# Moving the output adds and the sums of x from VectorE to GpSimd in an LSTM-RNN kernel

### What does this kernel compute?

```python
# L0: LSTM
xz = jnp.einsum('ntd,dk->ntk', x, Wx) + b
def step(carry, xz_t):
    prev_h, prev_c = carry
    z = xz_t + prev_h @ Wh
    ai, af, ao, ag = jnp.split(z, 4, axis=1)
    ...
    next_c = f * prev_c + i * g
    next_h = o * jnp.tanh(next_c)
# L1: RNN
xw = jnp.einsum('ntd,dh->nth', x, Wx) + b
def step(h_prev, xw_t):
    h_next = jnp.tanh(xw_t + h_prev @ Wh)
...
x = x + _L0_cond_ref(x, cond_1024, L0_cond_Wx, L0_cond_Wh, L0_cond_b)
x = x + _L1_cond_ref(x, cond_1024, L1_cond_Wx, L1_cond_Wh, L1_cond_b)
```

### Which lines change?

GpSimd gets `rnn_out` for all blocks but the last, and the four sums of x of `sums_of_x`, with waits for what they read. VectorE keeps the outputs of the last block, in a function renamed `last_rnn_out`. The diff, cut:

```diff
@@ GpSimd
+            def rnn_out(r):
+                pool.wait_ge(rnn_tanh_ready, r + 1)
+                here = y1[r // BT % YB][:, place(r), :, :]
+                nc.gpsimd.tensor_tensor(here, here, rnn_z[:, :, :], ALU.add).then_inc(out_summed, 1)
+
+            def sums_of_x(b):
+
+                pool.wait_ge(x_loaded[b % XB], 16 * (b // XB + 1))
+                first, second = xT[b % XB][:, 0:KH, :], xT[b % XB][:, KH:C, :]
+                sums = {i: x_sums[:, :, i - S3, :] for i in (S1, S2, S3, S4)}
+                done = 4 * (b - DIRECT)
+                if b == DIRECT:
+
+                    pool.wait_ge(t_lo_ready, 2 * T_PIECES)
+                else:
+
+                    pool.wait_ge(x_lo_ready, parts_of_x(b))
+                nc.gpsimd.tensor_tensor(sums[S1], first[:, :, SECOND], second[:, :, SECOND],
+                                        ALU.add).then_inc(x_summed, 1)
+                nc.gpsimd.tensor_tensor(sums[S3], first[:, :, FIRST], first[:, :, SECOND],
+                                        ALU.subtract).then_inc(x_summed, 1)
+                pool.wait_ge(x_summed, done + 1)
+                nc.gpsimd.tensor_tensor(sums[S2], sums[S1], first[:, :, FIRST],
+                                        ALU.subtract).then_inc(x_summed, 1)
+                pool.wait_ge(x_summed, done + 3)
+                nc.gpsimd.tensor_tensor(sums[S4], second[:, :, FIRST], sums[S2],
+                                        ALU.subtract).then_inc(x_summed, 1)
...
-                if k.load_x and not k.prologue:
-                    max_of_x(k.b + 2)
+                for s in range(BT):
+                    if (k.rnn_before if s == 0 else k.rnn) and not k.last:
+                        rnn_out(k.early_rnn_step(s))
+                    if s == 0 and k.load_x and not k.prologue:
+                        max_of_x(k.b + 2)
+                    if s == (3 if k.b + 2 == DIRECT else 2) and k.load_x and k.b + 2 >= DIRECT:
+                        sums_of_x(k.b + 2)
@@ VectorE
-            def sums_of_x(b):
...
                 if middle:
-                    rnn_out(r)
+                    last_rnn_out(r)
                 dve.wait_ge(y_hi_ready, t + 1)
                 nc.vector.scalar_tensor_tensor(
                     y1_parts[k.parity][1][:, :, here], y1[k.b % YB][:, s, :, :], scale_xy[k.b % 3][:, 1:2],
                     y1_parts[k.parity][0][:, :, here], ALU.mult, ALU.subtract).then_inc(y_lo_ready, 1)
-                if rnn_step:
-                    rnn_out(r)
...
-                    if k.load_x and k.b + 2 >= DIRECT and s == (3 if k.b + 2 == DIRECT else 2):
-                        sums_of_x(k.b + 2)
```

More of the change, by code:

```diff
@@ L972, in rnn_lower, with last_rnn_out @@
                                                ALU.subtract).then_inc(rnn_ready, 1)
-            def rnn_out(r):
+            def last_rnn_out(r):
                 here = y1[r // BT % YB][:, place(r), :, :]
```

### What does the profiler show before the change?

The page is one execution under the profiler, slowest core; times in us unless marked ns, Lnnn a source line. Parts: engine busy times, 40 slices in busy tenths (PEclk is TensorE's granted clock), DMA queues, the critical chain, the costliest instruction groups (busy, mean ns, idle before and its releaser), DMA issues.

```text
span 1699.9 us, 70861 instructions
## 1 busy us (share of the span) xinstructions
PE 1653.5 (97%) x32336; PEld 1623.6 (96%) x32336; DVE 1395.3 (82%) x2952; ACT 868.6 (51%) x2116; POOL 18.8 (1%) x42
## 2 busy tenths in 40 slices
PE   4899999999999999999999999999999999999996
PEld 3789999999999999999999999999999999999996
DVE  7888888888888888888888888888888888888877
ACT  4554545555545545545545555555545545544543
POOL 0000000000000000000000000000000000000000
PEclk9999999999999999999999999999999999999999
DMA  7102100000000000000000000000000000000000
GB/s 255 59 14 76 40 15 27 28 28 15 28 15 27 28 28 15 27 15 27 28 28 15 27 16 27 28 27 15 26 17 27 28 27 15 17 26 27 15 15 27
DMA packets 17261, 52.92 MB, mean 31 GB/s; under 512 B 1472, under 2 KB 1600, under 8 KB 16960
## 3 DMA queue, kind: packets, MB, share of 16 engines
q1 hardware_dynamic: 16816, 48.25, 7.8%
q10 hardware_dynamic: 144, 0.13, 0.0%
HBM read 31.60 MB, written 16.78 MB: 28 GB/s over the span
## 4 chain that ended last, share of the span: by engine, by line
PE 91%; DVE 5%; ACT 1%; issue 1%; DMA 0%; POOL 0%; DVEq 0%; POOLq 0%
PE ps_proj L1109 13%; PE ps_proj L1086 12%; PE ps_ig L1097 10%; PE ps_fo L1097 9%; PE ps_ig L1109 9%; PE ps_diff L1109 9%; PE ps_fo L1098 5%; PE ps_ig L1098 5%; PE ps_rnn L1097 5%; PE ps_fo L1101 3%; PE ps_ig L1101 3%; PE ps_rnn L1098 2%; PE ps_fo L1100 2%; PE ps_ig L1100 2%; PE ps_rnn L1101 2%
## 5 line engine op out<-in xcount | busy, mean ns | idle before, releaser
L1097 PE MATMUL ps_ig<-h_parts,wh_hi 128*128 128x128 f16 x3072 | 356.0, 220 | 6.4 <-DVE wh_lo L705 3.9
L1097 PE MATMUL ps_fo<-h_parts,wh_hi 128*128 128x128 f16 x3072 | 354.5, 220 | 0.0
L1098 PE MATMUL ps_ig<-h_parts,wh_lo 128*128 128x64 f16 x3072 | 352.4, 193 | 0.0
L1098 PE MATMUL ps_fo<-h_parts,wh_lo 128*128 128x64 f16 x3072 | 351.1, 193 | 0.0
L1097 PEld LDWEIGHTS ps_ig<-h_parts,wh_hi 128*128 128x128 f16 x3072 | 288.4, 98 | 8.0 <-issue 5.7
L1097 PEld LDWEIGHTS ps_fo<-h_parts,wh_hi 128*128 128x128 f16 x3072 | 287.5, 98 | 0.1
L1098 PEld LDWEIGHTS ps_ig<-h_parts,wh_lo 128*128 128x128 f16 x3072 | 274.4, 98 | 0.0
L1098 PEld LDWEIGHTS ps_fo<-h_parts,wh_lo 128*128 128x128 f16 x3072 | 273.6, 98 | 0.0
L579 ACT ACTIVATE z_ig<-z_ig 128x256 f32<-128x256 f32 x128 | 53.3, 417 | 414.5 <-DVE z_ig L834 414.5
L1101 PE MATMUL ps_ig<-h_parts,wh_hi 128*128 128x128 f16 x1024 | 225.7, 220 | 0.0
L1101 PE MATMUL ps_fo<-h_parts,wh_hi 128*128 128x128 f16 x1024 | 225.3, 220 | 0.0
(11 more groups left out here) (164 smaller groups left out, 5433.4 us busy)
## 6 DMA issues: line engine op xcount, KB each, us to landing
xT<-in_x SPq DMA_DIRECT2D x32, 512.0 KB, 3.5
out<-arena SPq DMA_DIRECT2D x32, 512.0 KB, 2.7
arena<-in_Wx SPq DMA_DIRECT2D x5, 1024.0 KB, 8.5
arena<-in_Wh SPq DMA_DIRECT2D x5, 1024.0 KB, 13.8
spare<-in_Wx SPq DMA_DIRECT2D x8, 512.0 KB, 5.2
spare<-in_h ACTq DMA_DIRECT2D x1, 128.0 KB, 4.1
bias<-in_biases SPq DMA_DIRECT2D x1, 10.0 KB, 11.7
```

Source lines behind the costliest of these rows:

```text
L1097: nc.tensor.matmul(whole, hi, both, start=(k == 0), stop=False)
L1098: nc.tensor.matmul(first, lo, upper, start=False, stop=False)
```

### How long did it take before?

| what | value |
|---|---|
| time, median of 3 runs | 1702.47 us (1702.12 to 1702.67) |
| the profiled execution | 1701.8 us; its span 1699.9 us, mean granted TensorE clock 0.998 |
| TensorE busy (PE) | 1653.5 us, 97% of the span |
| VectorE busy (DVE) | 1395.3 us, 82% |
| ScalarE busy (ACT) | 868.6 us, 51% |
| GpSimd busy (POOL) | 18.8 us, 1%, 42 instructions |
| chain that ended last | PE 91%, DVE 5%, ACT 1%, issue 1% |

### Faster or slower?

Run time went up by 1.4%.

The kernel became slower: 1726.11 us (1725.81 to 1727.03, 4 runs) against 1702.57 us (1702.12 to 1702.84, 4 runs), a ratio of 1.0139 with a 95% interval of 1.0127 to 1.0152: slower by 1.4%, clear of the spread of the runs. The profiled execution has a span of 1724.5 us, 24.6 more than the 1699.9 of before, at a mean granted clock of 0.999.

A forecast was written before the change was run, and what follows sets the result against it. TensorE was taken as the bound, busy 1538.78 of 1540 us, so nothing could be won. To the unchanged 1702.5 us came a stall of 21 to 33 us in 28 blocks; forecast 1725 us, range 1701 to 1742.

The forecast's parts named there:

- The mechanism named: Third step of a block: GpSimd's sums of x lie beside VectorE's chain, delay the RNN operand, and TensorE waits; slower 0.62.
- the stall forecast: TensorE's wait for the RNN operand: 0.8 to 1.2 us in each of 28 blocks, 21 to 33 us.
- Nothing to win: Between 100 and 1640 us: shortening VectorE's work frees no time; at most about 1.3 us of TensorE's gaps can be won.
- The output adds are harmless: Three or four output adds per block, each about 0.42 us on VectorE, are not on the path; new waits are loose.
- The two engines hold each other up: Third step: GpSimd's and VectorE's adds with two SBUF inputs exclude each other; from the skill page, shown by no row before.
- three holds: On VectorE's chain to the RNN operand: each at least an add's 0.42 us, together putting the operand off 1.3 to 1.7 us.
- The slack: RNN operand, third step: ready at 806.59, TensorE begins on it at 807.10, so 0.51 us of delay costs nothing.
- The count of 28: The number of blocks with four sums of x, each expected to make TensorE wait 0.8 to 1.2 us.
- The slack of h: Third step: h is ready at 808.04 and read from 809.80, a slack of 1.76 us.

### Why was the prediction right?

Forecast were 1725 us (1701 to 1742) and slower with a chance of 0.62; 1726.11 us were measured. The mechanism named was the right one. That the number came out within about 1 us is luck: the stall forecast, 21 to 33 us, was larger than the one measured, 19 us, and a cost that the prediction did not have, some 4 us at the start, made up for it.

**The main cause of the measured outcome.** GpSimd makes the four sums of x beside VectorE's chain to the RNN's operand, the two engines hold each other up in instructions that read two tensors from SBUF, and TensorE, which bounds the kernel, waits for that operand in 27 blocks. With the sums back on VectorE and the output adds left on GpSimd the kernel took 1706.93 us, and with all of the change kept but the sums begun after the step's y, 1706.72 us: 19 us of the 23.5 hang on the place of the sums.

**Nothing to win.** That TensorE was busy for 1538.78 of 1540 us, so that a shorter VectorE frees no time, was right: VectorE's busy time fell by 32 us and the time rose.

**The output adds are harmless.** Right: with the 119 output adds alone on GpSimd a block took 51.21 us, against 51.20 before, and TensorE's waits for the operand stayed at 6.1 us. The reason is the place. Three of a block's four adds lie beside instructions of VectorE that read an operand from PSUM, and one of these kept its 0.75 us. The fourth meets VectorE's sum for y, with two inputs in SBUF, and draws it out from 0.42 to 0.95 us, but TensorE does not wait for it.

**The two engines hold each other up.** This was a supposition, since no row of before had both in such adds. It is shown now: the three instructions of VectorE on the way to the operand, each with two inputs in SBUF, took 0.66, 0.83 and 0.94 us beside GpSimd's sums and 0.42 without, while with writes alone on GpSimd in the same place they took 0.42 again and the kernel 1707.43 us. The Trainium skill, page "SBUF — State Buffer", section "SBUF: two separate sides", states this as a pair of ports with an exclusive lock: a VectorE instruction with two SBUF inputs is shut out only by a GpSimd instruction that reads SBUF, one in a fast mode by any. The runs agree on the first half, by these 0.42 us beside the writes. They fit the second: beside the writes a one-input cast was drawn out from 0.29 us to 1.16. That this cast runs in a fast mode is inferred from its 0.29 us for 256 elements, where the others need 0.42.

**The size of the stall.** Forecast were three holds, 1.3 to 1.7 us on the operand, 0.8 to 1.2 us of waiting after a slack of 0.51 (the time by which the operand had been ready before TensorE took it), 21 to 33 us in 28 blocks. Three instructions were indeed held, in every one of 27 blocks, but by 0.23, 0.41 and 0.52 us, about 1.2 us in all. A block became 0.74 us longer, which makes 20 us over the 27. The mis-sized term is the length of a hold: it was taken as at least a whole add, but an instruction of VectorE is held only for what is left of GpSimd's when it comes, as each of the three ends 0.28 us after the sum that it met. The slack was read rightly: 1.2 − 0.51 = 0.7. The count of 28 was one too many, as the first sums lie in a fourth step and brought no wait.

**The slack of h.** Right: h, the LSTM's result that the next step's products read, was ready 1.76 us early, and no wait for it was added. Even with the cast of h drawn out to 1.16 us, beside GpSimd's writes, TensorE waited no more for it.

**What the prediction did not see.** The start. The first maximum on GpSimd begins at 10.15 us in place of 5.38, and everything behind it waits: 4.1 to 4.3 us of the time. With the output adds alone on GpSimd, or the sums later in the step, these stay (1706.93 and 1706.72 us against 1702.62 of the kernel before, run beside them). With one maximum more as GpSimd's last instruction the first one began at 5.77 us and the kernel took 1722.81 us, 3.3 less. So the start hangs on what GpSimd did last in the execution before: maxima before the change, adds after it. The likeliest carrier is the code that GpSimd holds. About 1 us of the start is left open.

### What carries over to other kernels?

Work moved to GpSimd is not gone from VectorE where both read SBUF (here three instructions of 0.42 us became 0.66 to 0.94): look at which instructions of VectorE will lie beside it and how much slack each of their readers has, and place GpSimd's adds, with a wait if need be, where VectorE reads PSUM or where nobody waits. When an engine that is not the bottleneck is relieved, the best case is no change, so only the risks need a sum. Read the start of the program too when a new kind of instruction comes to GpSimd.

### What was not expected of the hardware?

- A change between maxima and adds on GpSimd costs some 6 to 8 us during which the profile shows only issue: 7.39 us from a maximum to the next add, 5.86 from an add to the maximum put in at the end. The Trainium skill, page "GPSIMD Engine Reference", section "2.1 Instruction dispatch", tells of about 6 µs for the first call into freshly loaded code, with no instruction of its own in the profile; these two rows agree to within about a microsecond and a half, while the idle time at the start, 9.72 us in the kernel after, is longer. Inside the blocks the change is hidden, since nothing waits for GpSimd there: with the output adds alone a block took 51.21 us.
- The state that GpSimd is left in outlasts an execution: an instruction put in at the end of the program moved its first maximum from 10.15 to 5.77 us.
- The holding goes both ways: with the sums later in the step, the fourth took 1.05 us instead of 0.73 beside an add of VectorE with two inputs in SBUF.
